# Register loads of sixteen tiles' accumulator positions at the head of each pass of four groups, in a four-layer graph network

### What does this kernel compute?

```python
edge_index = jnp.stack([src, dst])
x = _layernorm(x + L0(x))   # h = x @ W; out = segment_sum(h[src] * norm, dst); batch norm, relu
x = _layernorm(x + L1(x))   # per head: m = gated message of x[src], x[dst], edge; segment_sum(m, dst)
x = _layernorm(x + L2(x))   # msg = relu(x[src] @ W + b); segment_sum(msg, dst)
x = _layernorm(x + L3(x))   # e = cos(x[src], x[dst]); p = segment softmax; segment_sum(x[src] * p, dst)
```

### Which lines change?

The helper `block_bases` loads the positions of sixteen tiles, four groups, in one call. In the plain passes, the message sweep, the score sweep and the weighting sweep the call is made at the first of the four groups of a pass, and the registers are held for the other three. The plain pass is rewritten so that the step of group g makes the one-hot of group g+1 and then adds group g; the order of one-hots and additions stays as it was. In the weighting sweep the addition of group g-4 now stands ahead of the weighting of group g, where the addition of group g-2 stood behind it.

```diff
--- before.py
+++ after.py
@@ -358,6 +358,9 @@
         def tile_bases(engine, g):
             return bases(engine, dst_t[0:1, bass.ds(g * G, G)])
 
+        def block_bases(engine, g):
+            return bases(engine, dst_t[0:1, bass.ds(g * G, U * G)])
+
 
         @block.vector
         def _(dve):
@@ -501,22 +504,24 @@
             dve.wait_ge(t0_out, 16)
 
             def plain(p):
-                def body(g, k, s, inside):
+                def hot(g, k, s):
                     after(dve, p.sums, g - 1)
                     if p is p0:
                         after(dve, hot_kept[s % 2], 16 * (2 * k + s // 2))
                     one_hot(onehot[s % 2], g).then_inc(p.hot, 1)
-                    if inside or g >= 1:
-                        add(g - 1, (s + 1) % 2)
-
-                def add(g, s):
-                    regs = tile_bases(DVE, g)
+
+                def body(g, k, s, inside):
+                    if s == 0:
+                        held[:] = block_bases(DVE, g)
+                    if inside or g + 1 < NG:
+                        hot(g + 1, k + (s + 1) // U, (s + 1) % U)
                     dve.wait_ge(p.sums, g + 1)
                     for t in range(G):
-                        add_tile(p.added, g, t, acc[0:D, 0, bass.ds(regs[t], WIN)],
-                                 psum[0:D, s, t * WIN:(t + 1) * WIN])
-                steps(dve, body, NG, U)
-                add(NG - 1, 1)
+                        add_tile(p.added, g, t, acc[0:D, 0, bass.ds(held[G * s + t], WIN)],
+                                 psum[0:D, s % 2, t * WIN:(t + 1) * WIN])
+                held = []
+                hot(0, 0, 0)
+                steps(dve, body, NG, U, spare=U)
                 dve.wait_ge(p.added, T)
             plain(p0)
             for s in range(2):
@@ -561,12 +566,15 @@
                 V.tensor_tensor(halves(pair[s][:, :, D:PAIR]), halves(pair[s][:, :, D:PAIR]),
                                 q[z].unsqueeze(2).to_broadcast([P, G, 2, H * D]), ALU.mult).then_inc(products, 1)
 
+            held = []
+
             def sweep1(i, k, s, inside):
 
                 now = [inside or 0 <= i - lag < NG for lag in range(5)]
                 z, odd = s % 2, (s + 1) % 2
-                if now[4]:
-                    regs = tile_bases(DVE, i - 4)
+                if now[4] and s == 0:
+                    held[:] = block_bases(DVE, i - 4)
+                regs = held[G * s:G * s + G]
 
                 def stats(t):
                     for h in range(H):
@@ -758,16 +768,15 @@
 
             def weigh(g, k, s, inside):
 
-                after(dve, b_sums, g - U + 1)
+                if inside or g >= U:
+                    add3(g - U, s)
                 dve.wait_ge(b_in[s], 32 * (k + 1))
                 V.tensor_tensor(weighted[s], rows3[s][:, :, 0:SUM3],
                                 score[:, bass.ds(g * G, G)].unsqueeze(2).to_broadcast([P, G, SUM3]),
                                 ALU.mult).then_inc(b_hot, 1)
-                if inside or g >= 2:
-                    add3(g - 2, (s + 2) % U)
             steps(dve, weigh, NG, U)
-            add3(NG - 2, (NG - 2) % U)
-            add3(NG - 1, (NG - 1) % U)
+            for g in range(NG - U, NG):
+                add3(g, g % U)
             dve.wait_ge(b_added, T)
 
 
@@ -1076,8 +1085,13 @@
                     last = M.transpose(psum[0:D, 0, t * P:(t + 1) * P], rows3[s][:, t, 0:D], ident[:, :])
                 last.then_inc(a_turned, 1)
 
-            def dots3(g, s):
-                regs = tile_bases(PE, g)
+            held = []
+
+            def dots3(g, slot):
+                s = slot % 2
+                if slot == 0:
+                    held[:] = block_bases(PE, g)
+                regs = held[G * slot:G * slot + G]
                 pe.wait_ge(a_xt, g + 1)
                 after(pe, a_pick, g - 1)
                 for t in range(G):
@@ -1087,7 +1101,7 @@
 
             def score_step(g, k, s, inside):
                 turn3(g, k, s)
-                dots3(g, s % 2)
+                dots3(g, s)
             steps(pe, score_step, NG, U)
 
             dve_done("scores")
```

### What did one profiled run look like?

How to read it: one execution, slowest core, us unless ns; L and a number is a source line. 1 busy time by engine, 2 the same in 40 slices (tenths; PEclk the granted TensorE clock), 3 DMA queues, 4 the chain that set the end, 5 groups by cost and what they waited for, 6 DMA issues and landing times.

```text
span 16019.3 us, 229397 instructions
## 1 busy us (share of the span) xinstructions
PE 10983.9 (69%) x50845; PEld 8128.3 (51%) x50846; DVE 9762.8 (61%) x26061; ACT 5387.6 (34%) x11340; POOL 10409.0 (65%) x9753
## 2 busy tenths in 40 slices
PE   6999996888888887888888886333333444444565
PEld 4666664656666665666566665222222333333454
DVE  4222224999989899999999897232233333333565
ACT  1111111666666666666666664000000000000000
POOL 5666664778778788787887684666665666666100
PEclk9999998899889899898999897555555555555676
DMA  4555554333333344343333342111111111111464
GB/s 138 173 173 173 170 174 152 122 120 121 119 111 122 119 122 121 120 122 121 122 122 121 112 122 69 23 23 23 23 23 24 44 43 44 43 43 44 124 172 132
DMA packets 961346, 1636.69 MB, mean 102 GB/s; under 512 B 196915, under 2 KB 517588, under 8 KB 959637
## 3 DMA queue, kind: packets, MB, share of 16 engines
q1 hardware_dynamic: 648628, 992.01, 19.1%
q0 software_dynamic: 312672, 644.17, 15.6%
HBM read 1240.49 MB, written 394.93 MB: 102 GB/s over the span
## 4 chain that ended last, share of the span: by engine, by line
PE 30%; another core or an unknown queue 18%; issue 17%; DVE 12%; ACT 10%; POOL 6%; DVEq 3%; DMA 2%; SPq 0%; ACTq 0%; POOLq 0%
PE psum L951 8%; POOL arena L1140 6%; ACT arena L827 6%; PE psum L1004 4%; PE psum L940 4%; PE psum L986 3%; PE psum L994 3%; DVE acc L430 3%; PE psum L1084 3%; PE psum L1017 2%; DVE arena L573 1%; ACT arena L841 1%; ACT arena L833 1%; DVEq L353 1%
## 5 line engine op out<-in xcount | busy, mean ns | idle before, releaser
L1140 POOL DMA_INDIRECT arena<-table,idx_blk x6464 | 6480.4, 1003 | 2953.8 <-issue 2015.2
L430 DVE TENSOR_TENSOR acc<-acc,psum 64x128 f32 (+2 forms) x6464 | 2038.0, 315 | 3148.4 <-remote 1871.0
L827 ACT ACTIVATE arena<-arena 128x128 f32<-128x128 f32 x6464 | 2657.8, 489 | 281.7 <-issue 144.7
L940 PE MATMUL psum<-arena 128*64 128x128 f32 x6464 | 1563.1, 420 | 1579.6 <-DVE arena L423 957.9
L940 PEld LDWEIGHTS psum<-arena 128*64 128x64 f32 x6464 | 1247.5, 220 | 1996.0 <-issue 1061.3
L1140 POOL DMA_INDIRECT arena<-table1q,idx_dst x1616 | 1838.3, 1138 | 492.2 <-issue 492.2
L1004 PEld LDWEIGHTS psum<-wm,arena 128*128 128x128 f32 x12928 | 1789.9, 208 | 677.6 <-issue 479.2
L1004 PE MATMUL psum<-wm,arena 128*128 128x64 f32 x12928 | 1867.2, 292 | 117.8 <-ACT arena L841 82.9
L994 PE MATMUL psum<-arena,wvu 128*128 128x512 f32 x3232 | 1889.9, 668 | 21.4 <-issue 17.3
L833 ACT ACTIVATE arena<-psum,cols 128x512 f32<-128x512 f32 x1616 | 1250.8, 774 | 1635.6 <-remote 915.0
L1084 PE MATMUL psum<-acc,arena 64*128 x3232 | 835.4, 437 | 1277.9 <-ACT arena L885 884.2
(11 more groups left out here) (168 smaller groups left out, 11681.0 us busy)
## 6 DMA issues: line engine op xcount, KB each, us to landing
kept_keys<-arena SPq DMA_DIRECT2D x404, 512.0 KB
arena<-kept_keys SPq DMA_DIRECT2D x404, 512.0 KB
arena<-kept_hot SPq DMA_DIRECT2D x808, 256.0 KB, 2.7
arena<-table,idx_blk POOLq DMA_INDIRECT x6464
arena<-in_edge_t SPq DMA_DIRECT2D x808, 128.0 KB
kept_hot<-arena SPq DMA_DIRECT2D x404, 256.0 KB
kept_rows<-arena SPq DMA_DIRECT2D x404, 132.0 KB
arena<-kept_rows SPq DMA_DIRECT2D x404, 132.0 KB, 2.1
```

The source lines that it names most:

```text
L430: V.tensor_tensor(at_, at_, sums, ALU.add).then_inc(added, 1)
L827: A.activation(to, at_, ACT.Identity, bias=shift[z][:, n:n + 1], scale=rstd[z][:, n:n + 1]).then_inc(normed, 1)
L940: last = M.matmul(psum[0:D, z, t * WIN:(t + 1) * WIN], rows[s][:, t, :], onehot[z][:, t, :], start=True, stop=True)
L1140: K.indirect_dma_start(out=dst[:, t, :], out_offset=None, in_=table, in_offset=bass.IndirectOffsetOnAxis(ap=idx[:, t:t + 1], axis=0)).then ...
```

### What were the times without the change?

| what | us |
|---|---|
| median of 3 runs | 15970.46 |
| lowest and highest run | 15929.43, 16011.78 |
| profiled execution, its own time | 16021.33 |
| its span | 16019.3 |
| PE busy (matmul) | 10983.9 (69%) |
| VectorE (DVE) busy | 9762.8 (61%) |
| ScalarE (ACT) busy | 5387.6 (34%) |
| GpSimd (POOL) busy | 10409.0 (65%) |
| mean granted TensorE clock, share of full | 0.777 |

### Did it help?

Run time went up by 0.97%.

The changed kernel takes 16128.01 us (median of 10 runs, 16048.31 to 16194.18) against 15974.25 us (10 runs, 15915.37 to 16011.78) of the kernel before: ratio 1.0097, 95% interval 1.0075 to 1.012. It is 1% slower. The profiled execution has a span of 16117.8 us against 16019.3 us, 98.5 us more; the medians differ by 154 us, so the two traces account for two thirds of the slowdown.

A forecast was written before the change was run, and what follows sets the result against it. VectorE was taken to set the pace in the weighting sweep and be fullest in the message sweep, sharing its chain with ScalarE and PE. Gains of 70 + 60 + 5, 135 us off 15970, gave 15840 us, range 15740 to 15960.

The forecast's parts named there:

- The price of a long load: All five sweeps: one load of sixteen takes about 0.45 us against 1.38 us for four short ones, saving VectorE 0.25 us a group.
- The message sweep: VectorE, the fullest engine, idles 132 us before step heads for the load; half of 100 us and a little more, 60 us gained.
- That an early end of VectorE's work carries through: Message sweep: VectorE, busy 6184 of 6800 us, shares the chain with ScalarE and PE, so about half its saving shortens the sweep.
- The weighting sweep: VectorE sets the pace until PE's 1.97 us matmuls catch the gain: 0.17 us a group, 70 us; the changed order costs nothing.
- The other three sweeps: Two plain passes and score sweep hang on key matmuls, gathers, remote waits and PE; together 0 to 10 us gained.
- The way to the other side: Sixteen registers cost up to 1.4 us, each fourth step late, pipelines stumble in two sweeps: near 16100 us; slower given 0.09.

### Why was the prediction wrong?

The prediction was 15840 us, 130 us faster than before; the kernel took 16128 us, 154 us slower than the 15974 us beside it. The main cause: in the message sweep of layer 1 (404 steps, one for each group of four tiles) the one load of sixteen positions in a pass of four steps stops VectorE, at the head of a step, for as long as the four short loads together had, and with the stop in one piece the sweep took 7248 us in place of 7087 us.

**The price of a long load: wrong, and the first step to fail.** I took a load of sixteen positions for 0.45 us, nearly all of it a fixed wait. The trace shows 1.10 us, against 0.344 us for four, so it grows by some 0.063 us with each register (0.757 us for 12 more). Four groups pay 1.10 in place of 1.38 us: 0.07 us a group, not 0.25 us.

**The message sweep: wrong in sign on this chip (the first chip, below), and the main cause of the result.** I counted 60 us of gain, half of what VectorE would get back. It gets back nothing: from 2900 to 9500 us it stood still ahead of the steps' heads for 132 us in 377 stops before and for 130 us in 93 stops after, because three short stops of about 0.25 us and one of 0.6 us in a pass became one of 1.40 us. A stop in the timeline of the kernel before (start, us, in brackets the idle time ahead of it):

```profile
5012.68 1.46 DVE L573 BATCH_NORM_STATS2 arena<-arena 128x6 f32<-128x128 f32 x7 [0.24 <-issue]
```

and one in the changed kernel, with the piece of its chain of waits that lies inside it, the load:

```profile
5000.35 1.65 DVE L581 BATCH_NORM_STATS2 arena<-arena 128x6 f32<-128x128 f32 x8 [1.40 <-issue]
...
4999.03 1.10 DVEq L353
```

In the two traces, 98.5 us apart, the whole slowdown lies in this sweep, 161 us longer; the weighting sweep gives 62 us back. By place in the pass, the step that holds the load went from 17.78 to 19.09 us in the mean and the one before it from 17.39 to 17.81 us, while the other two together went from 34.53 to 34.39 us. By kind of step, the 403 steps account for the loss in two parts of similar size. Ordinary steps took 17.42 us in the mean, 0.22 us more, about 87 us together; the shortest steps did fall, from 16.8 to 16.4 us, but VectorE waited 192 us for ScalarE's gates (its sigmoids) where it had waited 87 us. And the steps over 19.5 us, of some 21.4 us each, went from 23 to 40, 25 of the 40 the step of a pass that holds the load; beyond an ordinary step they cost about 90 us before and 161 us after, 71 us more. That the loads of the message sweep move this sweep is shown on another chip, where they moved it the other way: it took 8518 us in the kernel before, 7610 us with these loads alone changed, and 7607 us with the whole change. The granted clock of TensorE in the sweep fell from 0.89 to 0.87 with the change, in the ordinary steps from 0.90 to 0.88; no run tells how much of the longer ordinary steps is the clock, and how much of the lower clock is PE's longer waits.

**A second rhythm, which the prediction did not have at all.** In slow steps ScalarE waits about 7 us, PE waits 5.5 us for it, and the matmuls behind that wait run at 1.2 GHz, 1.97 for 1.10 us; the step takes 21.9 us for 17.3. With one short load a step this rhythm, once it has begun, can last: 97 steps on end on one chip, 25 in the mean of 13 stretches. With one long stop in each pass it ends soon, after 2 steps in the mean and 8 at the most there. It does not begin more readily on that chip: 51 stretches in 297 ordinary steps, for 13 in 82. On the chip of the prediction it does, 29 stretches in 363 ordinary steps for 11 in 380, and there it was short before too, 2 steps in the mean. That the long stop ends it is shown by a kernel in which the first step of each pass loads sixteen positions and uses four, while the others still load theirs: with 213 us of such stops for 138, it was 5.2% faster than the kernel before where that took 17457 us. So the same change is 1.0% slower on the chip of the prediction, where the kernel before had only 23 slow steps, and 5.6% faster on a chip where it had 321. The measured outcome here is the first of these: little slow rhythm to end, and the costs of more entries and of dearer ordinary steps. That reading of the first chip is argued from its two traces; the kernel with the long stop was not run there.

**That an early end of VectorE's work carries through: wrong.** I read 6184 busy of 6800 us as VectorE setting the pace. With the load moved behind a 1.22 us multiplication, where it holds up nothing at the head, the sweep took 7523 us, against 7324 us with it at the head on the same chip. An engine that is 91% busy in a ring with two others is not by that one whose saved time the kernel saves.

**The weighting sweep: near in size, and in part by luck.** I counted 70 us from the loads, worked out with the load at 0.45 us; it went from 928.5 to 866.0 us, 62.5 us less. The measured price of the load gives only 28 us. PE did catch up, from 3.3% to 24.2% of the chain, as forecast, though with this sweep alone changed, on another chip, the sweep took 880 us and PE had 3.6%. With the new order and the short loads it took 909 us, so the order, which I had down as free of effect, gives some 19 us and the loads some 43 us, while the granted clock rose from 0.77 to 0.81; no run shows whether the clock makes the rest. The split is uncertain by the 11 to 14 us by which this sweep moved when only code of other sweeps was changed. The step of 2.15 us that I set PE's 1.97 us against was that of one group; the mean was 2.30 us.

**The other three sweeps: right.** The score sweep took 2518 and 2521 us, the first plain pass ended within 2 us of where it had, and the stretch with the second one became 7 us shorter. A load of 1.11 us on PE stayed hidden.

**The way to the other side: right in kind.** It named a load whose time grows with its count, a late step in four and pipelines that stumble there, and gave 16100 us. The 16100 us lie near the 16128 us measured, but not by its own working: 0.3 us a group in two sweeps of 404 groups is 242 us, which ends near 16210 us, and one of the two sweeps gained. Its size for the load, 1.4 us, was over the 1.10 us measured, and its chance, 9% for a slower kernel, was far too low.

What stays open: why PE's signal comes late in a slow step. ScalarE waits for the signal that PE's transposes are done, and in the step looked at PE raised it 6.7 us after the transposes had ended by their records, together with five other signals; nothing in the traces names what holds them. On the chip with 321 slow steps, some 330 of the 366 waits of over 3 us ahead of a sigmoid that have no named releaser ended 1.3 to 2.1 us after GpSimd's last gather instruction, which points to the gathers, but no run took them away. Nor is it known why the rhythm lasts on some chips and not on others. And no run on the first chip isolates the message loads; the 161 us there are put down to them because the loads are all that was changed in that sweep, because no code is fetched again in it (31 packets of the instruction queue in the whole trace, for 29), and because the kernel with these loads alone changed matched the whole change to 3 us on another chip.

### What carries over to other kernels?

Price an instruction that fetches n things by two measured points before batching it; here four cost 0.344 us and sixteen 1.10 us, so a quarter of the loads saved a fifth of their time. In a loop in which three engines hand work round, spread short stops and one long stop of the same sum are different kernels: look at the distribution of step times, and where it has two humps, ask of a change how often each is entered and left, not how much work it saves. A result of 1% in such a loop can have the other sign on the next chip, as here, so profile both kernels on more than one.

### What did the runs show of the hardware?

- A register load on VectorE from SBUF took 0.344 us for four values and 1.10 us for sixteen; on PE 0.332 and 1.11 us. VectorE had nothing to do for 1.40 us around the long one, and for 0.24 us around a short one (0.64 us at the end of a loop pass).
- The same program took 15974 us on one chip and 16833, 17587 and 17457 us on three others (the fastest runs 15915, 16607, 17203 and 17308 us); in the pair of traces, 1431 of the 1516 us between the spans were in one sweep.
- PE's signals can come in a bunch and late: six of them, for work that its records put into 3.9 us, were raised within 0.3 us, the first two 6.7 to 7.2 us after that work, and ScalarE stood still for it.
- A loop pass of the same 346 VectorE instructions, with other code ahead of it, fetched its code again in each pass: 515 packets for 29, and a stop of 3.7 to 4.6 us a pass.
